# Moving half of a normalisation in front of a PSUM copy in ScalarE's program order

## The edit

ScalarE's copy of quarter 1 of x1 (`copy_out(1)`) used to stand in front of both halves of the next image's normalisation. Now the first half of the normalisation stands in front of that copy and the second half behind it. No instruction is added, removed or resized, and the order on the other engines is the same.

```diff
                 copy_out(0)
                 act.wait_ge(u_done, i + 1)
                 nc.scalar.activation(u_sb, UX[:, :].rearrange("p (h c) -> p h c", h=CH), ACT.Copy).then_inc(u_out, 1)
+                if more:
+                    normalise(i + 1, nxt, 0)
                 copy_out(1)
                 if more:
-                    normalise(i + 1, nxt, 0)
                     normalise(i + 1, nxt, 1)
                 if stage_b:
                     keep_aw(i - 1)
```

## The program it belongs to

```python
def _gn(v, G=32, eps=1e-05):
    g = v.reshape(B_, G, C_ // G, H_, W_)
    m = jnp.mean(g, axis=(2, 3, 4), keepdims=True)
    s = jnp.var(g, axis=(2, 3, 4), keepdims=True)
    return ((g - m) / jnp.sqrt(s + eps)).reshape(v.shape)

def _L0_conv_ref(embedx, W_qkv, b_qkv, W_proj, b_proj):
    p = jnp.einsum('oc,bchw->bohw', W_qkv, embedx) + b_qkv[None, :, None, None]
    ph = p.reshape(b, NUM_HS, DIM_1H, hw)            # q = k = v = ph
    att = jnp.einsum('bhdn,bhen->bhde', q, k) * scale
    att = jax.nn.softmax(att, axis=-1)
    out = jnp.einsum('bhde,bhen->bhdn', att, v).reshape(b, c, h, w)
    return jnp.einsum('oc,bchw->bohw', W_proj, out) + b_proj[None, :, None, None]

x = x + _L0_conv_ref(_gn(x), W_qkv, b_qkv, W_proj, b_proj)
x = x + _L1_conv_ref(_gn(x), codebook, bias)         # depthwise 7 x 7
```

## Where the time went without the edit

| what | value |
|---|---|
| time, median of 3 runs | 512.75 us (511.85 to 513.18) |
| the profiled execution's own time | 512.23 us |
| its span in the trace | 510.4 us |
| granted TensorE clock, mean | 0.998 |
| busy: TensorE matmul / VectorE / ScalarE / GpSimd | 94% / 85% / 60% / 40% of the span |
| a step of the first block, 149.07 to 167.12 us | 18.05 us: TensorE busy 17.58, VectorE 15.14, ScalarE 9.33, GpSimd 8.68 |

### Its profile

One profiled execution on the slowest core, in us unless ns is written; L12 is line 12 of the kernel. 1 busy time (PEld: TensorE's weight loads), 2 busy tenths in 40 slices (PEclk: granted clock), 3 DMA queues, 4 the chain that ended last, 5 costly groups with the idle time before them and its releaser, 6 DMA issues.

```text
span 510.4 us, 10690 instructions
## 1 busy us (share of the span) xinstructions
PE 480.5 (94%) x3402; PEld 418.6 (82%) x3402; DVE 435.3 (85%) x1212; ACT 305.2 (60%) x794; POOL 204.8 (40%) x113
## 2 busy tenths in 40 slices
PE   2899899999999999999999998999999999999995
PEld 2678678787877877777787787989999999999994
DVE  4987988887888788788888759699999999999995
ACT  1356256345536635644663535778888888878860
POOL 3102552463365256346426637514262433423600
PEclk9999999999999999999999999999999999999999
DMA  7732022022012202202000000135445272533445
GB/s 217 211 106 83 2 84 82 2 83 83 14 70 82 71 11 82 82 4 78 1 2 0 1 16 23 55 95 135 113 113 156 70 221 59 171 111 113 116 120 149
DMA packets 52933, 41.95 MB, mean 82 GB/s; under 512 B 12146, under 2 KB 46654, under 8 KB 52894
## 3 DMA queue, kind: packets, MB, share of 16 engines
q1 hardware_dynamic: 52908, 41.63, 28.2%
HBM read 24.69 MB, written 17.05 MB: 82 GB/s over the span
## 4 chain that ended last, share of the span: by engine, by line
PE 52%; POOL 16%; ACT 13%; DVE 9%; issue 6%; DMA 2%; SPq 1%; POOLq 1%; DVEq 0%; ACTq 0%
PE bank L1057 11%; PE bank L1059 10%; PE bank L1058 10%; POOL band L427 6%; POOL band L418 6%; PE bank L962 6%; ACT band L498 5%; PE bank L945 3%; PE bank L1020 3%; ACT yT L498 2%; PE bank L894 2%; ACT yT L529 2%; POOL columns_room L412 2%; PE bank L986 2%; PE bank L907 2%
## 5 line engine op out<-in xcount | busy, mean ns | idle before, releaser
L511 ACT ACTIVATE band<-bank,edge 128x192 f32<-128x192 f32 x488 | 153.7, 530 | 32.4 <-PE bank L1059 25.7
L471 POOL TENSOR_TENSOR yT<-yT,soft_room 128x2048 f32 (+3 forms) x20 | 66.8, 3346 | 102.0 <-DMA soft_room<-shift_rows 100.6
L1057 PE MATMUL bank<-yT,band 128*128 (+1 forms) x512 | 104.0, 285 | 0.8 <-DVE nt_room L866 0.8
L1059 PE MATMUL bank<-yT,band 128*128 (+1 forms) x512 | 99.0, 275 | 0.0
L427 POOL TENSOR_TENSOR band<-yT 128x2048 f32 (+1 forms) x14 | 50.4, 3600 | 113.0 <-ACT yT L529 113.0
L1058 PE MATMUL bank<-yT,band 128*128 (+1 forms) x512 | 95.6, 268 | 0.0
L962 PE MATMUL bank<-nt_room,band 128*128 128x256 f32 x352 | 83.0, 380 | 0.5 <-ACT yT L529 0.5
L868 DVE TENSOR_TENSOR yT<-yT,weights 128x512 f32 x64 | 81.9, 1280 | 0.0
L1057 PEld LDWEIGHTS bank<-yT,band 128*128 128x128 f32 x512 | 77.5, 191 | 2.5 <-issue 1.2
L1058 PEld LDWEIGHTS bank<-yT,band 128*128 128x128 f32 x512 | 77.8, 192 | 0.0
L1059 PEld LDWEIGHTS bank<-yT,band 128*128 128x128 f32 x512 | 77.7, 192 | 0.0
(11 more groups left out here) (113 smaller groups left out, 692.6 us busy)
## 6 DMA issues: line engine op xcount, KB each, us to landing
out<-yT SPq DMA_DIRECT2D x15, 1024.0 KB, 5.8
yT<-in_x SPq DMA_DIRECT2D x10, 1024.0 KB, 5.5
band<-in_x SPq DMA_DIRECT2D x5, 1024.0 KB, 5.5
weights<-table_rows SPq DMA_DIRECT2D x16, 256.0 KB, 3.4
soft_room<-shift_rows SPq DMA_DIRECT2D x16, 128.0 KB, 6.0
band<-in_x SPq DMA_DIRECT2D x2, 512.0 KB, 4.4
out<-yT SPq DMA_DIRECT2D x2, 512.0 KB, 3.8
taps<-book_wide SPq DMA_DIRECT2D x12, 24.5 KB
```

The lines of the kernel that those rows point to most:

```text
L471: return pool.tensor_tensor(own, own, shifts[:, u, chans, images].rearrange("p c b -> p b c").unsqueeze(3) .to_broadcast([P, images.stop - ...
L511: ins = nc.scalar.activation(dst, src, ACT.Copy, scale=keep)
L1057: T.matmul(dst[:, c, :, :], band[:, par, CB + ch, :], src, start=True, stop=False)
L1059: ins = T.matmul(dst[:, c, :, 0:HG - 1], band[:, par, ch, :], src[:, :, 1:HG], start=False, stop=True)
```

## Measured

The edit hardly moved the run time (-0.37%).

The changed kernel takes 510.94 us (median of 5 runs, 510.41 to 511.21) where the kernel before takes 512.93 us (median of 5, 511.85 to 513.18). The ratio is 0.9963, with a 95% interval of 0.9948 to 0.9978: faster by 0.37%, or 2.0 us. The profiled execution of the changed kernel took 511.14 us with a span of 509.4 us, at a mean granted clock of 0.998, as before.

A forecast was written before the change was run, and what follows sets the result against it. TensorE works almost without a pause; removing its 0.47 us wait is kept only in part, with softmax and ScalarE's copies close behind. 14 steps x 0.15 = 2.1 us gain, giving 510.6 us, range 508.6 to 512.3.

The forecast's parts named there:

- The times forecast for ScalarE's new order: ScalarE, first-block step: first half from about 152.5 to 153.7, copy ends near 154.3, second half near 155.4 us.
- 14 equal steps of 0.15 us: First block, steps 1 to 14: each gains 0.15 us, adding up through the loop via N to 2.1 us.
- the softmax and ScalarE's copies as the next bounds: Behind TensorE's wait: exponentials gain about 0.03 to 0.1 us; the copy behind the attention product about 0.15 sooner.
- most of the wait comes back at the softmax: TensorE's 0.47 us wait goes, but maxima, ready only at 156.05, let the exponentials gain about 0.03 to 0.1 us.
- The way to a slower time: Later quarter 1 copy holds quarter 3's bank: 0.3 us TensorE wait per step gives about 517 us; slower 0.06.

## Looking back

### Why the prediction was right in sum, and where a step of it was not

**What makes the kernel faster.** In steps 1 to 14 of the first block TensorE used to wait 0.47 us (0.38 in some steps) for the second normalised half of the next image. ScalarE, meanwhile, idled 2.2 us in front of its copy of quarter 1, the last 0.84 of them with the statistics of that image already out (152.44 to 153.28). The change starts half of the normalisation, 1.24 us, in that gap, which moves the copy 0.44 us back, and TensorE's wait goes. That the earlier image makes the gain, and not the copy's new place, is shown: with the old order on ScalarE, and the second half of the normalisation cut to half its columns from image 5 on, the kernel fell from 512.64 to 511.69 us, and steps 4 to 14, in which the cut acts, took 197.27 us where the kernel before takes 198.42 and the changed one 197.32. ScalarE comes sooner to its exponentials by that cut as well, but that alone does not make the gain: with both halves in front of the copy it waited 0.64 us for the maxima of the softmax, as in the changed kernel, while TensorE waited for a PSUM bank, and the kernel took 514.5 us.

**The forecast of the time** was 510.6 us with a gain of 2.1 us; it took 510.94 us, 2.0 us less than before. The times forecast for ScalarE's new order held: the copy ends at 154.33 us (forecast 154.3) and the second half at 155.44 (155.4). The direction and the sum held too, but the sum was right with terms of other sizes, whose errors go in opposite directions; that it came so near is in part luck.

**The step that was mis-sized: 14 equal steps of 0.15 us.** The trace has 0.59 us in step 1 (17.96 to 17.37 us), 0.01 in step 2 (19.90 to 19.89) and 1.20 us in the 12 steps behind it, 0.10 each. Three errors:

- *The hold by GpSimd was missed.* GpSimd squares each image of x1 and folds the squares by three additions, 4.22 us together. The forecast named the softmax and ScalarE's copies as the next bounds and let the gain add up from there through the loop. GpSimd's fold does not move with it: its start follows the copy of quarter 3, and that copy does not end sooner. In a step that begins at 141.69 us in both traces, the copy ends at 159.07 us after the change and 159.03 before, while the step's last product, which VectorE's next work follows, begins at 159.67 in place of 159.74. So VectorE's instruction for the group means ran into the fold's end and took 276 ns in place of 192 (medians). With the third of the additions left out of the changed kernel it took 192 ns again, steps 3 to 14 came down by another 0.09 us each, and the kernel to 509.77 us; with the same addition left out of the kernel before, nothing moved (ratio 1.0006, interval 0.9996 to 1.0016). Without the hold steps 3 to 14 gain 0.19 us each, a little more than the forecast 0.15.
- *Step 1 was taken for a step like the others.* From step 2 on VectorE sums the folded squares of an earlier image in front of the softmax; step 1 has no such sum. In the kernel before, VectorE waited 0.77 us for ScalarE's exponentials there, so the softmax had room, and after the change TensorE works through the step without a pause (17.37 us busy of 17.37). It gains 0.59 us though its wait was 0.38: in the records its matmuls overlap when they follow each other without a pause, and a wait breaks that too. From the start of the 16 matmuls in front of the first transposes to the start of the 4 behind them it took 4.93 us before and takes 4.33.
- *Step 2 was counted and gained nothing.* It is nearly 2 us longer than the others in both kernels. There the first addition of GpSimd's fold (2.35 us) holds a VectorE addition that takes 0.16 us in the other steps for 2.31 us, and TensorE waits 1.67 us for what follows on VectorE. The step kept nothing of the change because the softmax, behind the sum of squares, was late: with that sum moved behind the softmax, and the third addition left out, the step took 19.31 us.

**That most of the wait comes back at the softmax** was forecast and held: in the changed kernel TensorE waits 0.34 us for the attention, and ScalarE 0.64 us for the maxima. In the step that begins at 141.69 us in both traces TensorE is 0.68 us ahead behind the first transposes (156.46 in place of 157.14 us), 0.18 at the product with the attention (157.83 in place of 158.01) and 0.07 at the last product. Moving VectorE's sum of squares behind the softmax, on top of leaving out the fold's third addition, gave a further 0.57 us in step 2, but only 0.10 us a step after that, since the late sum let GpSimd's square begin late, and the square then held another of VectorE's instructions (0.64 us for an addition of 0.16). How much of the wait the softmax alone would give back in steps 3 to 14, without a hold, stays open.

**The way to a slower time** that was named, the bank that quarter 3 needs, did not come about: the copy of quarter 1 ends at 154.33 us and TensorE's matmuls of the quarters run without a gap to 155.75. It is a real limit a little further on. With both halves in front of the copy TensorE waits 0.54 us for that bank and the kernel takes 514.5 us. Its price was put too high: 517 us for 0.3 us of wait in each step treats that wait as wholly new, while the real one mostly takes the place of the old wait (18.17 us a step against 18.05).

### What to carry to other kernels

When a wait of the busiest engine is removed, ask of every engine in the loop what its start hangs on: whatever does not move forward by as much comes closer, and the next bound may be an instruction that has no semaphore with its neighbour at all. Compare busy times as well as idle times of two traces, instruction by instruction: a hold inside an instruction showed here as a longer duration, and in no bracket of the engine that was held. And look at the first steps of a pipeline apart: step 1 here lacks some of the work of the later ones and shows what the change gives without it, and step 2 has a stall of its own, nearly as large as the whole gain.

### What the runs showed of the hardware

While GpSimd runs one of its additions or squares on SBUF operands, a small VectorE instruction with two SBUF operands that started beside it ended only 0.02 to 0.05 us behind the end of the GpSimd one: 0.29 us in place of 0.19 beside the last fold, 0.59 in place of 0.19 beside an addition of 0.66 us, 0.64 in place of 0.16 beside the square of 3.60 us, 2.31 in place of 0.16 beside the first fold of 2.35 us. A larger one, an addition of 128x512 in the second block of the kernel before (329.81 us), took 4.59 us in place of 0.68 and ended 0.55 us behind a GpSimd addition of 4.08 us. VectorE's reductions of one operand kept their 0.18 to 0.19 us beside the same fold. Between two GpSimd instructions that follow each other directly a held one came through. Not every GpSimd instruction holds: beside its power function on 128x4 (150.07 us in the kernel before, 1.02 us long) VectorE's four instructions with two SBUF operands (149.90 us) kept 0.21 to 0.22 us each.

The Trainium skill, "SBUF — State Buffer", section "SBUF: two separate sides", describes a port pair that VectorE and GpSimd share as an exclusive lock: a VectorE instruction with two SBUF inputs and a GpSimd instruction that reads SBUF exclude each other for the whole instruction. This case's traces agree for the additions and the squares, with the durations above, and differ for the power function, beside which nothing was held by the records; there the measurement decides. The lock is given back at the end of each instruction, as the passage between two additions at 169.17 us shows in the changed kernel with one more addition put into the fold.
